# Gates of the first two chunks finished on ScalarE, and another order of steps and of the head's loads, in an RG-LRU and mixture-attention kernel

**Profiler page.** One profiled execution on the slowest core, in us unless ns is written; L12 is line 12 of the kernel. 1 busy time (PEld: TensorE's weight loads), 2 busy tenths in 40 slices (PEclk: granted clock), 3 DMA queues, 4 the chain that ended last, 5 costly groups with the idle time before them and its releaser, 6 DMA issues.

```text
span 265.3 us, 4747 instructions; the slowest of 8 cores (259.0 to 265.3 us)
## 1 busy us (share of the span) xinstructions
PE 247.2 (93%) x1657; PEld 159.6 (60%) x1657; DVE 205.5 (77%) x478; ACT 113.5 (43%) x247; POOL 68.0 (26%) x111
## 2 busy tenths in 40 slices
PE   8697499999999999999999999999999999999880
PEld 3585268888978445555464454456576777767530
DVE  3679589989899897749879698769998545866884
ACT  2777256402404160145223514333433465747842
POOL 5244040021000130002101212404233525126455
PEclk9999869999999999999999999999999999999995
DMA  5899940004355025352002464411160020737402
GB/s 89 203 253 192 262 153 4 0 20 82 101 135 144 2 49 113 59 151 86 4 0 49 99 96 96 103 57 53 34 78 19 2 79 0 117 74 104 88 0 79
DMA packets 45149, 22.11 MB, mean 83 GB/s; under 512 B 29252, under 2 KB 42822, under 8 KB 45126
## 3 DMA queue, kind: packets, MB, share of 16 engines
q1 hardware_dynamic: 45126, 21.81, 36.2%
HBM read 12.86 MB, written 2.13 MB: 56 GB/s over the span
## 4 chain that ended last, share of the span: by engine, by line
PE 79%; SPq 7%; DMA 6%; POOL 3%; DVE 2%; issue 1%; ACT 1%; POOLq 0%; DVEq 0%; ACTq 0%
PE banks L666 78%; DMA x<-x 4%; SPq L571 3%; SPq L557 2%; DMA v<-vs 2%; POOL side L1442 2%; PE banks L716 1%; POOL rs L1452 1%; PE banks L769 1%; SPq L561 1%; SPq L582 0%; PE banks L802 0%; DVE st L1148 0%; ACT tmp L1019 0%; DVE x L1145 0%
## 5 line engine op out<-in xcount | busy, mean ns | idle before, releaser
L666 PE MATMUL banks<-xm,wqkv 128*128 128x256 f16 (+1 forms) x864 | 134.2, 309 | 0.0
L666 PEld LDWEIGHTS banks<-xm,wqkv 128*128 128x128 f16 x864 | 83.1, 98 | 43.6 <-issue 1.0
L1442 POOL TENSOR_TENSOR side<-side,tmp 128x256 f32<-128x256 f32 x48 | 37.9, 790 | 112.7 <-ACT tmp L1019 109.8
L666 PE MATMUL banks<-wo_e,a 128*128 128x512 f16 x192 | 48.2, 379 | 0.1
L1287 DVE TENSOR_TENSOR xm<-x1t,mk 128x2048 f16<-128x2048 f16 (+1 forms) x40 | 40.7, 1022 | 0.6 <-DMA mk<-mask_rows 0.6
L1352 DVE SCALAR_TENSOR_TENSOR x<-banks,cw,x 128x256 f32<-128x256 f32 x64 | 30.9, 482 | 9.1 <-PE banks L666 7.4
L666 PEld LDWEIGHTS banks<-wo_e,a 128*128 128x128 f16 x192 | 18.2, 98 | 17.5 <-issue 1.6
L1019 ACT ACTIVATE tmp<-banks,cw 128x256 f32<-128x256 f32 x48 | 20.7, 470 | 13.8 <-issue 13.6
L666 PE MATMUL banks<-xh,wr 128*128 128x512 f32 (+1 forms) x80 | 23.5, 383 | 3.0 <-DVE xl L1099 1.8
L969 ACT ACTIVATE p<-banks,negmax 128x128 f32<-128x128 f32 (+7 forms) x16 | 11.8, 741 | 28.2 <-DVE negmax L1304 22.7
L1422 POOL TENSOR_TENSOR vp<-mv,epsilons 128x4 f32<-128x4 f32 (+1 forms) x5 | 2.5, 505 | 69.4 <-DVE mv L1159 69.4
(11 more groups left out here) (151 smaller groups left out, 295.8 us busy)
## 6 DMA issues: line engine op xcount, KB each, us to landing
mk<-mask_rows SPq DMA_DIRECT2D x12, 256.0 KB, 6.1
x<-x SPq DMA_DIRECT2D x3, 512.0 KB, 8.3
y<-x SPq DMA_DIRECT2D x3, 512.0 KB, 3.0
xm<-q_proj SPq DMA_DIRECT2D x2, 512.0 KB, 10.0
xm<-k_proj SPq DMA_DIRECT2D x2, 512.0 KB, 11.0
pt<-v_proj SPq DMA_DIRECT2D x2, 512.0 KB, 9.3
x_late<-xt SPq DMA_DIRECT2D x4, 256.0 KB, 5.7
pt<-o_proj SPq DMA_DIRECT2D x1, 1024.0 KB, 9.1
```

The lines of the kernel that those rows point to most:

```text
L666: r = pe.matmul(dst, lhsT=w, rhs=m, start=first and n == 0, stop=last and n == len(pairs) - 1)
L1442: pool.tensor_tensor(side[:, j % 2, :], side[:, j % 2, :], tmp[:, n % TMP_RING, :], ALU.add).then_inc(sem("side_added"), 1)
```

**Old kernel.**

| what | before |
|---|---|
| time, median of 3 | 268.86 us |
| the profiled execution's own time | 267.07 us |
| its span, slowest core (core 5) | 265.3 us |
| spans of the eight cores | 259.0 to 265.3 us |
| TensorE matmul busy | 247.2 us (93%) |
| VectorE, ScalarE, GpSimd busy | 205.5, 113.5, 68.0 us |
| core 5, first 40 us: moved by DMA | 7.64 MB, mean 191 GB/s |
| core 5, chain that ended last: the wait for the load x<-x of chunk 1 | 10.51 us, from its issue at 20.42 us |
| core 5, chain that ended last: the wait for v<-vs near the end | 4.13 us, from 243.62 us |

**Task.**

```
x:[16,1024,256]
u = x@Wi.T + bi;  g = sigmoid(x@Wg.T + bg)
h_t = g_t*h_(t-1) + (1-g_t)*u_t            # scan over the 1024 tokens
x1 = layernorm(x + h@Wo.T + bo)
logits = (x1/|x1|) @ (sim/|sim|) - sigmoid(gates)          # 8 experts
m = logits > 0, or the top two where none is;  r = softmax over m
q,k,v = sum over e of m[:,e] * (x1 @ {q,k,v}_proj[e])      # width 128
a = causal_softmax(q@k.T/sqrt(128)) @ v
y = layernorm(x1 + sum over e of m*r[:,e] * (a @ o_proj[e]))
```

**Patch.** With ACT_GATES = 0 the last step of the sigmoid (0.5*t+0.5) of chunks 0 and 1 is done by ScalarE (L913) and no longer by VectorE (L1107); the later chunks had it on ScalarE already. The rest is the order of steps, with no other function changed. SyncE's loads in order (c is a chunk, x_load the transposed input, load_x the input for the residual sum; sizes 256 KB for a w or for either load of chunks 0 and 1, 512 KB for those of chunk 2 and 3 and for half a q, k or v, 1024 KB for o):

```diff
-ACT_GATES = 2
+ACT_GATES = 0
...
-w_prep 1 | load_w 1 | x_split 0 0 | x_split 0 1 | keep_warm 0 | w_prep 0 | bo_split | x_load 0 | load_w 0 | gate 0 0 |
-    scan_in 0 0 | biases | tanh 0 0 | x_split 1 0 | gate 0 1 | scan 0 0 | tanh 0 1 | scan_in 0 1 | load_bo | x_split 1 1 |
...
-    sim_norm 2 | scan_in 2 0 | sim_norm 3 | norm_root 0 | gate 2 1 | sim_norm 4 | load_qkv 0 0 | h_split 1 0 | load_qkv 1 0 |
-    load_qkv 2 0 | x_load 3 | logits 0 | load_qkv 0 1 | h_split 1 1 | route_mask 0 | x1_add 1 0 | x1_sum 1 0 | mask_turn 0 |
-    tanh 2 1 | x_split 3 0 | w_high 1 0 | keep_warm 1 | w_low 1 0 | mask 0 0 | ln 1 | w_low 2 0 | spread 0 | mask 0 1 |
-    w_high 2 0 | spread 1 | inp 2 1 | load_qkv 1 1 | spread 2 | load_x 1 | scan_in 2 1
-qkv 0 0 1
-qkv 0 0 0 | x_split 3 1 | ln_apply 1 | spread 3
+x_load 0 | x_split 0 0 | keep_warm 0 | bo_split | x_split 0 1 | w_prep 1 | w_prep 0 | biases | tanh 0 0 | scan_in 0 0 |
+    x_split 1 0 | x_split 1 1 | gate 0 0 | scan 0 0 | scan_in 0 1 | load_bo | gate 0 1 | tanh 0 1 | load_w 1 | inp 0 0 |
...
+    keep_warm 1 | ln_apply 0 | w_low 0 0 | sim_norm 0 | h_split 1 0 | sim_norm 1 | tanh 2 0 | x1_turn 0 0 | sim_norm 2 |
+    sim_norm 3 | load_x 0 | x1_turn 0 1 | load_qkv 0 0 | sim_norm 4 | norm_root 0 | gate 2 1 | h_split 1 1 | load_x 1 |
+    logits 0 | inp 2 0 | route_mask 0 | gates_tanh | w_low 1 0 | x1_sum 1 0 | mask_turn 0 | w_high 1 0 | x1_add 1 0 | tanh 2 1 |
+    mask 0 0 | mask 0 1 | ln 1 | spread 0 | x_split 3 0 | spread 1 | inp 2 1
+qkv 0 0 1 | mask 0 2
+qkv 0 1 1 | load_qkv 1 0 | x_split 3 1 | load_x 2 | scan_in 2 0 | scan_in 2 1 | x_load 3 | w_high 2 0
+qkv 0 0 0 | load_qkv 2 0 | load_qkv 0 1
+qkv 0 1 0 | ln_apply 1 | spread 2 | w_low 2 0 | load_o | spread 3 | x1_turn 1 0 | scan 2 0 | x1_turn 1 1 | scan 2 1 | mask 0 3 |
+    inp 3 0
...
-qkv 5 4 2 | v_turn 4 | tile_end 1 3 | exp 1 7
-qkv 5 5 2
-qkv 5 6 2 | o_proj 1 4 1
-qkv 5 7 2 | qkv_out 4 2 | o_proj 1 4 3 | pv_tile 5 | p_turn 1 7 0 | p_turn 1 7 1 | o_proj 1 4 0 | weigh 4 | fin 1 0 4 |
+qkv 5 3 2 | exp 1 7
+qkv 5 4 2 | tile_end 1 2
+qkv 5 5 2 | o_proj 1 4 1 | qkv_out 4 2
+qkv 5 6 2 | v_turn 4
+qkv 5 7 2 | weigh 4 | tile_end 1 3 | o_proj 1 4 3 | p_turn 1 7 0 | pv_tile 5 | p_turn 1 7 1 | o_proj 1 4 0 | fin 1 0 4 |
```

**Predicted.** TensorE was taken to bound the kernel almost everywhere, so its idle or slow stretches count. Terms -4.5 (wait and clock), +0.4 (start) and -0.4 (end) summed to -4.5 us: 264.4 us forecast, range 261.5 to 267.8.

**Outcome.** Faster: a run takes 2.4% less time than it did.

The changed kernel took 262.52 us (median of 4 runs, 262.22 to 262.87) against 268.96 us for the kernel before beside it (4 runs, 268.38 to 269.40): 6.4 us less, ratio 0.9756 with a 95% interval of 0.9736 to 0.9775. Nothing in the counts of work moved: TensorE was busy 246.9 us (247.2 before), VectorE 205.6 (205.5), and 22.11 MB were moved in both.

The account below looks back on a forecast made before the run.

Parts of the forecast that it names:

- the idleness and the slow clock after it: Core 5, late load of x for chunk 1: TensorE idle 3.29 us, then slow clock; removing both saves 4 to 5 us.
- Core 7: Check on the forecast: it ended at 259.0 us with a clock of 0.991; the other cores should come near it.
- near 17: Estimated landing in us of the load of x for chunk 1, at the head's mean 191 GB/s, instead of 30.9.
- the clock: Two stretches of 5 us after the idleness on core 5, at 0.62 and 0.70: 1.3 to 2 us under real work.
- the term of the wait: VectorE's wait for x in x1_add 1 0 and TensorE's idleness, on core 5: 2.8 to 3.3 us to be saved.
- +0.4 for the start: Start of the kernel: 0.3 to 0.5 us may be lost, as w1 lands behind x and bo with the longer split.
- -0.4 for the end: Near the end, qkv_out 4 2 no longer behind tile_end 1 3 on VectorE: up to 0.9 us of TensorE's wait for v.
- the place of the turned mask: mask_turn 0 ahead of x1_add 1 0 on VectorE: with the earlier load, said to take the wait away; no separate size.
- the gate step: Gates' last step: 4 x 0.30 us leaves VectorE, about 4 x 0.51 us comes to ScalarE; roughly even on the first chain.

Follow-up runs that it names:

- the variant with the gap filled: The kernel before with 16 instead of 4 idle-filling products in keep_warm 1, just before TensorE's gap of 3.3 us; 267.29 us, ratio 0.9950.

**Why the time fell, and what the prediction got right and wrong.**

**The main cause is one load.** The 256 KB of x for chunk 1 were issued behind 5,120 KB of other loads (5,376 KB with themselves; the prediction has the latter as what stood ahead) and landed at 30.9 us on core 5; VectorE waited 2.3 to 3.5 us for it in x1_add 1 0 (the residual sum of chunk 1) on six cores, the copy of the turned router mask stood behind that step on VectorE, and TensorE had nothing to do for 2.8 to 3.9 us and then worked at the low clock. With that load alone moved ahead of the first half of k, and no step, gate or other load touched, the kernel took 263.03 us against 268.47 for the kernel before beside it: 5.4 us less, and within 0.5 us of the whole change (1.3 us by the ratios, with intervals that overlap). With all loads in the new order and the old steps it took 262.73.

**Right: where the loss lay and that it had two parts.** The prediction said that the idleness and the slow clock after it would both go. Both went: from 30 to 35 us TensorE was busy 4.68 us at a clock of 1.00, where it had been 2.07 us at 0.62. Core 7, which the prediction took as a check because it had not waited, stood at 259.0 us before, and all eight cores now stand at 257.7 to 260.5. The load landed at 18.4 us, where near 17 had been estimated; 2,816 KB at the 191 GB/s of that estimate are 15.1 us, so some 2 us of it had no source, and the landing was early enough by 10 us either way. The low level is half speed: in the kernel before the stretches of 2 us from 32 to 38 us on core 5 stand at a granted clock of 0.50, which is 1.2 GHz. The first of them:

```profile
32.00:34.00 2.00, 1.07 (x9) 0.80 (x9) 2.00 (x5) 0.68 (x2) 0.00 (x0) 0.50 1.06 330
```

This agrees with the Trainium skill, "TensorE: Matmul & The Clock Gate", section "What's actually happening", which has two levels of the clock, set by how busy the engine has been lately.

**Right in size for the clock.** The prediction put 1.3 to 2 us on it. From the start of x1_add 1 0 to the first qkv product it took 6.33 us at the low clock and, with the load moved forward, 4.64 us at the full one with the same work between, which is 1.69 us, and the next 12 products took 1.79 in place of 1.48 us: 2.0 us together.

**Too small: the term of the wait.** The prediction summed 2.8 to 3.3 us of idleness and the clock to 4 to 5 us; the load alone brought 5.4 and the whole change 6.4. The 2.79 and 3.29 us were read off core 5 of one execution, and taken off the median of all. But that execution had taken 267.07 us and the median was 268.86, so its share of the loss was probably smaller than the usual one; no execution at the median was traced, and this is argued. The landing of this load varies: in one execution of a variant it held VectorE from not at all on one core to 5.17 us on another, and the slowest core sets the time. Over 16 runs the kernel before took 266.41 to 269.99 us; the changed one took 262.22 to 262.87 over 4. Profiled execution against profiled execution, the difference was 267.07 - 262.22 = 4.85 us for the change and 267.07 - 262.56 = 4.51 us for the one load moved, which is what the sum had described. That the other terms of the sum cancelled, +0.4 for the start and -0.4 for the end, helped and was not established.

**Half wrong: that the place of the turned mask takes the wait away as well.** The prediction said that an early load and the turned mask's copy ahead of the residual sum both take the wait away. With that copy (mask_turn 0) alone put ahead of x1_add 1 0 and the load still late, the kernel took 266.40 us, only 1.5 us less: a split of x, a weight split and the first mask stood behind x1_add 1 0 still, and TensorE's idleness, 3.71 us on core 5, came after the spreads. The whole new order, gates on ScalarE included, does more: with it and the old loads the kernel took 264.83 us, 3.6 us less than before. And 2.0 us of that time were lost at the start, before this load mattered, as the new steps want x first and the old queue brings w1 first (the residual sum of chunk 0 started at 18.9 us and not at 16.9); without them it would be some 262.8 us, an estimate. Load order and step order are two cures of one loss, 5.4 and at least 3.6 us, and don't add up.

**Wrong: that the gate step is about even.** The prediction let 4 x 0.30 us off VectorE and 4 x 0.51 us onto ScalarE cancel. With the last step of the gates of chunks 0 and 1 back on VectorE in the changed kernel, the first qkv product started 1.7 us later and the time was 263.25 us, 0.7 us more by the medians and 1.5 us by the ratios (intervals overlap, so what it cost in time is weak; the 1.7 us hold on every core). In the new order two of the steps on core 5, and sim_square, meet a GpSimd subtraction and take 0.70 to 0.87 us, where the prediction counted 0.30 us a step. The Trainium skill, "SBUF — State Buffer", section "SBUF: two separate sides", says that GpSimd and some VectorE operations share one pair of ports as an exclusive lock, and that the later one is held off in full. The rows agree: a gate step that began at 12.08 us ended at 12.85, when GpSimd's pair had ended at 12.69; sim_square began at 17.03 and ended at 17.90, when GpSimd's had ended at 17.85.

**Seen, but made up again: the loss at the start.** The prediction put 0.3 to 0.5 us on w1 landing behind x. The first gate product started at a median of 8.14 us over the cores and 7.86 before, 0.3 us later. By the residual sum of chunk 0 it was gone: 16.9 us in both.

**Right in direction, and given back elsewhere: the end.** TensorE's wait of 0.9 us for v on core 5, of which the prediction used 0.4 us, is gone; its worth was not measured alone. But the first qkv product of the changed kernel starts 1.8 us ahead of that with the new loads and the old steps, and the time is only 0.2 us less by the medians (1.0 us by the ratios). On core 5, the slowest of the profiled execution, TensorE now waits 0.8 us near 167 us for a mask, as VectorE waits 3.9 us for mask rows from memory, and 0.4 us at 228 us for VectorE's additions. Some 0.4 us more is a spread that the new order puts behind the first product. These three would make up 1.6 us on that core; none was taken away by itself, so this sum is argued.

**What to carry to other kernels.**

A load's place in the queue belongs in the same list as the step that needs it: a 256 KB load behind 5 MB cost 5.4 us, and much of it came through steps that don't need it but stand behind the one that does. The two orders have to be changed together: new steps with the old queue lost 2.0 us at the start. When a wait is sized from a trace, look at how far the profiled execution's own time lies from the median, and at all cores; a wait on a contended transfer may be larger in the usual execution if the profiled one was a fast one. And before an operation is moved between engines, look at its duration beside the third engine, not only at its own mean.

**What was not expected of the hardware.**

The clock doesn't follow the length of a wait in a simple way. With the one load moved, core 5 and core 7 ran the same products with idle pieces of 0.51, 0.38 or 0.39, and 0.46 us, in stretches of equal activity (1.49 us busy in 26 to 28 us and 1.15 in 28 to 30 us on both); core 5 kept 1.00 and core 7 fell to 0.53 in 30 to 32 us. With the new steps and the old loads, core 7 was idle for 2.12 us in one piece and kept 1.00. In the kernel before, the clock fell on each of the seven cores whose TensorE was idle for 1.8 to 3.9 us ahead of the first spread. What tells these apart was not found.

The same 5,376 KB, in the same order, let the last of them be used at 26.7 us or before on one core of the kernel before and at 31.3 us on another, and at 33.3 us on a core of the variant with the gap filled.
